# A vision-transformer tower on one core: three reorderings ahead of the expert blocks

## The chip, the cores and the metric

The kernel runs on one core of a Trainium2 chip. The metric is the device time in microseconds (us) from start to end of one execution of the whole program, as the median of several. Lower is better. Engines are named TensorE (PE in the profile), VectorE (DVE), ScalarE (ACT), GpSimd (POOL) and SyncE (SP, which only issues transfers here).

## The reference

64 images of 64x64x3 are cut in 16 patches each, which gives 1024 tokens of 3840 features (the image and four shifted copies). Then:

```
h = layernorm(tokens) * gamma + beta @ W + b                  # 1024 x 192
a = layernorm(h); q, k, v = a @ W_qkv + b                      # attention in groups of 16 tokens
gw = softmax(gelu(v @ W_gp)); group_weight = gw @ gw.T
h = h + (mix of softmax(q k.T * scale * group_weight) and group_weight) @ v @ W_proj + b
x = layernorm(h)
v = clip(x @ v_w + v_b, -3, 3); a = -2 + v - 1j
G = 1 / (d + e - a)       # d, e: the recurrences d = a_i - 1/d over the 16 places, forwards and backwards
probs = softmax(x @ gate_w + gate_b); the best two of E = 8 experts, weights normalised
ffn = sum over the two of  weight * (gelu(x @ w1[e] + b1[e]) @ w2[e] + b2[e])      # 192 -> 768 -> 192
out = h + ffn + bk_scale * (clip([G.real, G.imag]) @ out_w + out_b)
```

## The kernel before

The kernel is written out by hand, one instruction list for each engine, with semaphores between them. What an engine's list holds is done in that order: an instruction that waits holds up all that stand behind it. The 1024 tokens are 8 tiles of 128 rows; most steps are done for two halves of four tiles (f = 0, 1).

**Patches and first norm (up to 54 us).** TensorE multiplies the pixels with the effective weights; VectorE makes h from this (L887), `bn_stats` and `bn_aggr` give mean and variance (L899, L902, L904). ScalarE's `deviation(f, turn)` takes the square root (L590), VectorE the reciprocal and the product with the mean, and ScalarE's `norm_rows` and VectorE (L914) scale two tiles each. TensorE turns the rows (L1320, L1323), ScalarE's `high_rows` copies them out rounded, VectorE takes the remainder, and the products for q, k, v and the groups follow.

**High and low parts.** A product is made exact to float32 by splitting each factor in a rounded high part and the remainder. For the first-layer weights of the experts, tile `w1p`, ScalarE's `high_w1(start, stop)` writes the negative high parts (L604) in the order of the list `HIGHS`, 16 in all, in the gaps of its other work. The low part is the sum of weight and negative high part: for pairs of experts GpSimd issues a copy-and-add transfer, `low_of_pair(g, low, rows)` (L380), after a wait for ScalarE; two thin ones it adds itself (L408). Before and after stand the low parts of the mixed weights (`low_parts`, L366 to L371) and the additions of h and the bias into `hb` (L414). ScalarE's list up to the first copy of q (L653) is: `high_w1(0, 2)`, `mixed_weights()` (last copy L577), `high_w1(2, 4)`, the root of the first half, its `norm_rows`, `high_w1(4, 5)`, `high_rows(0)`, the root of the second half, `high_w1(5, 6)`, `norm_rows` of the second half, `high_w1(6, 8)`.

**Groups' softmax.** ScalarE: Gelu (L661); VectorE: maximum and its subtraction (L937, L938); ScalarE: exponential (L666).

**Gate (85 to 104 us).** After the second norm TensorE makes the gate's logits (products with nine columns, L1448, L1449); VectorE finds the best two experts, and from ranks and prefix sums the tables by which the tokens are sorted in blocks of 128 rows for one expert each: the gather indices `gid`, the number of blocks `nblk`, and the expert of each block. TensorE does idle matmuls in some waits (`idle_work`, L1259).

**Recurrence.** The two recurrences over 16 places are done as a table `grow` of 18 rows in which a step makes row n + 2 from rows n and n + 1: three operations on GpSimd (L453, L454, L456), two on VectorE (L1142, L1143). GpSimd does the first `ON_POOL` = 10 steps, then issues the first gathers of rows (`gather_rows`, L476); VectorE does the other six after its work on the tables. `features()` (twelve small operations, L1149 to L1162) makes the real and imaginary parts from the table and raises `v_feat`, for which SyncE (two small transfers) and GpSimd (the tables of weights, L527) wait.

**Blocks.** For a block TensorE turns the gathered rows (L1502, L1503); ScalarE's `high_x` makes the rounded parts (L755 to L760), VectorE's `low_x(b)` the remainders (L1167, L1168; it waits for ScalarE's second operation). TensorE's up product (L1514 to L1524, five terms for each half of 768; L1523 and L1524 are those that need the remainders), ScalarE's `gelu` (L764), the turn of the hidden rows (L1529), VectorE's copy of these (`take_h`, L1183), and the down product (L1536, 12 matmuls), one block behind the up product. The first two blocks and block 2, into which the weights' tables and the base rows are put, are written out; the rest is a loop with a bound that is read at run time. `middle` (L1208) is VectorE's read of such a bound into a register. VectorE's list at the start of the blocks is: wait for GpSimd's steps, steps 10 to 12, `low_x(0)`, steps 13 to 15, `low_x(1)`, `features()`, `middle`, then `take_h(0)` and so on.

ScalarE's functions come in tables; a change of table is an instruction of its own (ACT_TABLE_LOAD in the profile, with the line of the function that needs it).

## Time and profile before

| | |
|---|---|
| median of 3 runs | 223.41 us (222.92 to 227.79) |
| the profiled execution | 223.47 us |
| its span, first to last instruction | 221.4 us |
| mean granted clock of TensorE | 0.954 of full speed |
| busy: TensorE, VectorE, ScalarE, GpSimd | 196.4, 132.6, 99.8, 99.7 us |

The span is the time on the core's own instructions; 2.07 us of the execution lie around it. TensorE's busy time includes idle matmuls and waits inside the pipeline, so it is not the time it needs. Times of instructions below are counted from the start of the span.

### The profile page before, as it was taken

Reading aid. Unit: us, or ns where it says so; the run is one execution under the profiler, and the core shown is the slowest. Engines: PE = TensorE matmul, PEld = TensorE weight load, DVE = VectorE, ACT = ScalarE, POOL = GpSimd, SP = SyncE. Lnnn points to the kernel's source line nnn. Section 1 sums busy time; section 2 is a strip of 40 time slices with the busy share of each in tenths; the row PEclk is TensorE's granted clock in tenths of the full one; section 3 lists DMA queues with packets and bytes.
Section 4 is the critical chain, followed back from the end, with each engine's and each line's share of the span. In section 5 each row is a group of like instructions: output and inputs, shape, how many; then the busy total and the mean of one; then the engine's idle time right before and its main releaser. Section 6 shows DMA issues by size and latency. Waiting matters only on the chain.

```text
span 221.4 us, 4119 instructions
## 1 busy us (share of the span) xinstructions
PE 196.4 (89%) x1182; PEld 171.6 (77%) x1183; DVE 132.6 (60%) x426; ACT 99.8 (45%) x232; POOL 99.7 (45%) x121
## 2 busy tenths in 40 slices
PE   8899999859999987878787999999999999999830
PEld 8899997338887866733556899999999999999720
DVE  3699997876568887578652743444544444444500
ACT  0645371888998664232461143333433334433300
POOL 5000017549904704187625045566547646553340
PEclk9999999988999999587999999999999999999995
DMA  6999992998789599999210323223121432242100
GB/s 203 306 333 415 306 214 30 284 266 157 141 107 251 99 120 97 335 317 412 91 37 22 107 41 49 44 39 53 39 39 20 53 55 36 37 52 32 18 6 4
DMA packets 14023, 29.15 MB, mean 132 GB/s; under 512 B 2802, under 2 KB 6864, under 8 KB 14009
## 3 DMA queue, kind: packets, MB, share of 16 engines
q1 hardware_dynamic: 8248, 20.16, 29.1%
q0 software_dynamic: 5472, 8.02, 25.2%
q10 hardware_dynamic: 288, 0.79, 0.9%
q8 instruction: 9, 0.15, 0.3%
q14 instruction: 6, 0.04, 0.1%
HBM read 21.42 MB, written 3.54 MB: 113 GB/s over the span
## 4 chain that ended last, share of the span: by engine, by line
PE 48%; DVE 22%; ACT 11%; issue 5%; POOL 5%; DMA 5%; DVEq 0%; SPq 0%; POOLq 0%; ACTq 0%
PE psE L1536 17%; PE psT L1529 5%; DVE early L822 4%; DVE early L816 3%; PE psT L1514 3%; PE psT L1523 3%; PE psT L1520 3%; PE psT L1524 3%; PE psT L1517 3%; DVE early L830 3%; POOL qk L454 2%; DMA attn<-in_mult_w_dram 2%; DVE bn L899 2%; DMA xg<-hn_rows,gid 1%; PE bank L1559 1%
## 5 line engine op out<-in xcount | busy, mean ns | idle before, releaser
L1536 PE MATMUL psE<-attn,qk 128*128 x240 | 43.3, 330 | 2.8 <-DVE qk L1183 2.8
L1536 PEld LDWEIGHTS psE<-attn,qk 128*128 128x128 f32 x240 | 38.5, 190 | 4.1 <-issue 3.3
L764 ACT ACTIVATE qk<-psT 128x384 f32<-128x384 f32 x40 | 19.2, 480 | 45.6 <-PE psT L1529 45.6
L1183 DVE COPY qk<-psT 128x384 f32<-128x384 f32 x40 | 20.4, 553 | 13.1 <-PE psT L1529 12.4
L1282 PE MATMUL psT<-early,X 128*128 128x193 f32 (+1 forms) x128 | 22.2, 327 | 0.0
L1282 PEld LDWEIGHTS psT<-early,X 128*128 128x128 f32 (+1 forms) x128 | 21.1, 190 | 0.0
L1514 PE MATMUL psT<-w1p,xan 128*128 x40 | 17.6, 441 | 0.6 <-ACT xbb L756 0.4
L1167 DVE SCALAR_TENSOR_TENSOR xal<-bank,xan 128x128 fp32r<-128x128 f32 x21 | 6.1, 291 | 17.9 <-ACT xbb L756 17.0
L496 POOL DMA_INDIRECT out_dram<-g_sb,cur x7 | 11.1, 1581 | 11.9 <-DMA out_dram<-bw_sb,cur 3.9
L1529 PE MATMUL psT<-cst,qk 128*128 128x128 f32 x120 | 16.4, 273 | 0.0
L496 POOL DMA_INDIRECT out_dram<-bw_sb,cur x7 | 11.0, 1578 | 11.1 <-DMA out_dram<-g_sb,cur 8.0
L755 ACT ACTIVATE xan<-bank 128x128 fp32r<-128x128 f32 x21 | 5.8, 277 | 21.1 <-PE bank L1503 21.1
L1529 PEld LDWEIGHTS psT<-cst,qk 128*128 128x128 f32 x120 | 14.2, 140 | 0.9 <-issue 0.2
L366 POOL TENSOR_TENSOR qal<-attn,qah 128x384 fp32r<-128x384 f32 x1 | 1.5, 1470 | 28.5 <-ACT qbl L577 28.5
L1517 PE MATMUL psT<-w1p,xah 128*128 x40 | 13.7, 342 | 0.1
L1520 PE MATMUL psT<-w1p,xbh 66*128 x40 | 13.6, 340 | 0.0
L1523 PE MATMUL psT<-w1p,xal 128*128 x40 | 13.6, 340 | 0.0
L1524 PE MATMUL psT<-w1p,xbb 128*128 x40 | 13.4, 336 | 0.0
L476 POOL DMA_INDIRECT xg<-hn_rows,cur x11 | 10.9, 992 | 5.5 <-issue 2.6
L1259 PE MATMUL psT<-offb 128*128 128x512 bf16 x42 | 12.7, 453 | 0.8 <-issue 0.8
L604 ACT ACTIVATE w1p<-w1p 128x768 fp32r<-128x768 f32 x16 | 12.8, 832 | 0.5 <-ACT hn L594 0.5
L476 POOL DMA_INDIRECT xg<-hn_rows,gid x10 | 10.0, 1000 | 6.2 <-PE bank L1503 2.9
(347 smaller groups left out, 453.9 us busy)
## 6 DMA issues: line engine op xcount, KB each, us to landing
attn<-in_w_dram SPq DMA_DIRECT2D x8, 576.0 KB, 14.2
X<-in_pixels_dram SPq DMA_DIRECT2D x6, 512.0 KB, 11.3
w1p<-in_w_dram SPq DMA_DIRECT2D x4, 768.0 KB, 8.6
w1p<-in_w_dram SPq DMA_DIRECT2D x8, 384.0 KB, 9.1
w1p<-w1p POOLq DMA_DIRECT2D x4, 768.0 KB, 8.1
attn<-in_mult_w_dram SPq DMA_DIRECT2D x6, 480.0 KB, 10.6
w1p<-w1p POOLq DMA_DIRECT2D x3, 384.0 KB, 10.0
X<-in_pixels_dram SPq DMA_DIRECT2D x2, 384.0 KB, 8.0
```

What stands on the lines that cost most here:

```text
L476: pool.indirect_dma_start(rows[:, :], None, hn2_rows, bass.IndirectOffsetOnAxis(index, 0)).then_inc(landed, 16)
L496: pool.indirect_dma_start(out, bass.IndirectOffsetOnAxis(index, 0), rows[:, :], None, bounds_check=last_row, oob_is_err=False, compute_op= ...
L764: act.activation(hg.rearrange("p (c n) -> p c n", c=FC)[:, :, rows], (b0, b1)[part][:, 0:FH].rearrange("p (n c) -> p c n", c=FC), ACT.Gelu ...
L1183: dve.tensor_copy(hT[:, 3 * part:3 * part + 3, :].rearrange("p c n -> p (c n)"), (b2k, b3)[part][:, 0:FH]).then_inc(S["v_hgT"], 1)
L1282: pe.matmul(tview[:, t // 2, t % 2, 0:D + 1], X[0:k, c, tok(t)], weff[0:k, c, :], start=(i == 0 and t % 2 == 0), stop=(i == CHUNKS - 1), s ...
L1514: pe.matmul(dst, xan[:, :], piece(AH), start=True, stop=False)
L1517: pe.matmul(dst, xah[:, :], piece(AL), start=False, stop=False)
L1520: pe.matmul(dst, xbh[0:HI + 2, :], piece(BL, HI + 2), start=False, stop=False)
L1523: pe.matmul(dst, xal[:, :], piece(AH), start=False, stop=False)
L1524: pe.matmul(dst, xbb[:, :], piece(BH), start=False, stop=True).then_inc(S[f"pe_up{part}"], 1)
L1529: mm = pe.transpose((b2k, b3)[part][:, (c % 3) * P:(c % 3 + 1) * P], hg[:, c * P:(c + 1) * P], ident)
L1536: mm = pe.matmul(b4[:, 0:D], hT[:, c, :], w2s[:, bass.ds(e * FC + c, 1), :], start=(c == 0), stop=(c == FC - 1))
```

## The change

- ScalarE: the square root of the first half comes in front of the third and fourth rounding of first-layer weights, and the roundings are spread anew: `high_w1(2, 3)` after the first half's rows, `high_w1(3, 5)` before the second half's, `high_w1(5, 8)` after them.
- GpSimd: `low_of_pair(3, AL)` goes in front of the low parts of the mixed weights, `low_of_pair(0, AL)` behind the two thin additions.
- The recurrence's tenth step goes from GpSimd to VectorE.
- ScalarE: one Gelu on a single column (tile `warm`, read by no one) stands behind the last step of the tables, before the blocks.
- VectorE: the read of `middle` goes behind steps 9 to 12, in front of `low_x(0)`; `features()` goes in front of `low_x(1)`.

```diff
--- before.py
+++ after.py
@@ -37,7 +37,7 @@
 ORDER = (0, 6, 1, 7, 2, 3, 4, 5)
 ON_DVE = 4
 WARM = 18
-ON_POOL, AT_FIRST = 10, 6
+ON_POOL, AT_FIRST = 9, 6
 OFF_ACT = 3
 EDGE = 96
 CROWS = [P] * INNER + [EDGE] * 2
@@ -396,11 +396,10 @@
             pool.tensor_tensor(ttmp[:, half[1], :], ttmp[:, half[1], :],
                                bw_sb[:, :].unsqueeze(1).broadcast_to([P, HALF, D]),
                                ALU.add).then_inc(S["p_tt"], 1)
+            low_of_pair(3, AL, P)
             pool.wait_ge(S["v_hnb"], 1)
             low_parts(wga[:, :], wgb[:, :], gah[:, 0:VG], gal[:, 0:VG], gbb[:, 0:VG], gbl[:, 0:VG], "a_g1", "p_g1")
 
-            low_of_pair(3, AL, P)
-            low_of_pair(0, AL, P)
 
             pool.wait_ge(S["v_hnb"], 2)
             for e in THIN_POOL:
@@ -408,6 +407,7 @@
                 pool.tensor_tensor(w1p[0:HI, e, BL, :], w1p[0:HI, e, BL, :], w1p[0:HI, e, BH, :],
                                    ALU.add).then_inc(S["p_lo"], 1)
 
+            low_of_pair(0, AL, P)
             pool.wait_ge(S["s_bpr"], 16)
             pool.wait_ge(S["v_h"], 2)
             for f in range(2):
@@ -629,17 +629,16 @@
 
             high_w1(0, 2)
             mixed_weights()
-            high_w1(2, 4)
             deviation(0, 2)
             act.wait_ge(S["v_nmr"], 1)
             norm_rows(h, 0)
-            high_w1(4, 5)
+            high_w1(2, 3)
             high_rows(0, b7)
             deviation(1, 3)
-            high_w1(5, 6)
+            high_w1(3, 5)
             act.wait_ge(S["v_nmr"], 2)
             norm_rows(h, 1)
-            high_w1(6, 8)
+            high_w1(5, 8)
 
             act.wait_ge(S["v_h"], 2)
             act.wait_ge(S["t_sum"], 1)
@@ -747,6 +746,7 @@
                 act.activation(ohoff[:, r, :], offsq[:, i, :], ACT.Relu, bias=cst[:, C_ONE:C_ONE + 1],
                                scale=-1.0).then_inc(S["a_off"], 1)
 
+            act.activation(warm[:, :], cst[:, C_ONE:C_ONE + 1], ACT.Gelu_apprx_tanh)
             act.wait_ge(S["v_emap"], 1)
             n = act.value_load(nblk[0:1, 0:1], min_val=TOP * TOKENS // P, max_val=EVEN)
 
@@ -1201,11 +1201,12 @@
                 dve.tensor_copy(cur[:, parity:parity + 1], gid[:, bass.ds(b, 1)]).then_inc(S["v_gidx"], 1)
 
             grow_chain(ON_POOL, 13)
+            middle = dve.value_load(nblk[0:1, 3:4], min_val=TOP * TOKENS // P // 2 - 4, max_val=EVEN // 2 - 4)
+
             low_x(0)
             grow_chain(13, PLACES)
+            features()
             low_x(1)
-            features()
-            middle = dve.value_load(nblk[0:1, 3:4], min_val=TOP * TOKENS // P // 2 - 4, max_val=EVEN // 2 - 4)
 
             def take_weights():
 
```

## Rows read from the trace of the kernel before

**Rows 1.** Busy time by stage: stage, length, each engine's busy us, clock, DMA.

```profile
54.00:68.00 14.00, 14.00 (x93) 11.89 (x92) 8.86 (x21) 13.85 (x22) 7.31 (x6) 1.00 0.87 161
...
129.00:206.00 77.00, 77.00 (x498) 74.55 (x498) 36.28 (x107) 29.39 (x97) 43.79 (x34) 1.00 0.28 40
```

**Rows 2.** Timeline, TensorE: start, us, line, out<-in, count, [idle before <-releaser].

```profile
117.46 2.21 PE L1536 MATMUL psE<-attn,qk 128*128 x12 [1.75 <-DVE qk L1183]
...
129.36 0.34 PE L1523 MATMUL psT<-w1p,xal 128*128 x1
...
131.47 2.16 PE L1536 MATMUL psE<-attn,qk 128*128 x12
```

**Rows 3.** Timeline, first norm, VectorE, ScalarE and GpSimd.

```profile
42.95 0.47 DVE L904 TENSOR_SCALAR var<-mv 128x4 f32<-128x4 f32 x1
...
43.24 0.40 ACT L577 ACTIVATE gbl<-wgb 1x241 fp32r<-1x241 f32 x1
...
45.15 0.19 ACT L590 ACTIVATE sd<-var 128x4 f32<-128x4 f32 x1
...
46.64 0.70 POOL L366 TENSOR_TENSOR gal<-wga,gah 128x241 fp32r<-128x241 f32 x1 [3.25 <-DVE hn L914]
...
51.45 0.99 ACT L594 ACTIVATE hn<-attn,nmr,rstd 128x192 f32<-128x192 f32 x2 [0.82 <-DVEq L912]
52.34 1.56 ACT L604 ACTIVATE w1p<-w1p 128x768 fp32r<-128x768 f32 x2
```

**Rows 4.** Timeline, GpSimd, VectorE and ScalarE, 50 to 61 us.

```profile
50.95 1.21 POOL L380 DMA_DIRECT2D w1p<-w1p  x1 [0.30 <-ACT w1p L604]
...
55.95 3.63 POOL L414 TENSOR_TENSOR hb<-attn,bpr 128x768 f32<-128x768 f32 x2
...
58.56 1.24 DVE L938 TENSOR_TENSOR attn<-attn,gred 128x196 f32<-128x196 f32 x1
...
60.75 0.35 ACT L666 ACTIVATE attn<-attn 128x196 f32<-128x196 f32 x1
```

**Rows 5.** Timeline, VectorE, 106 to 117 us.

```profile
106.39 0.26 DVE L1142 TENSOR_TENSOR qk<-qk 128x9 f32<-128x9 f32 x1
...
107.61 0.23 DVE L1143 SCALAR_TENSOR_TENSOR qk<-qk,slope 128x7 f32<-128x7 f32 x1
...
108.98 0.29 DVE L1167 SCALAR_TENSOR_TENSOR xal<-bank,xan 128x128 fp32r<-128x128 f32 x1 [1.14 <-ACT xbb L756]
...
110.71 0.22 DVE L1143 SCALAR_TENSOR_TENSOR qk<-qk,slope 128x4 f32<-128x4 f32 x1
...
112.59 0.29 DVE L1167 SCALAR_TENSOR_TENSOR xal<-bank,xan 128x128 fp32r<-128x128 f32 x1 [1.66 <-ACT xbb L756]
...
113.30 0.18 DVE L1149 COPY qk<-qk 64x32 f32<-64x32 f32 x1
...
116.28 1.02 DVE L1183 COPY qk<-psT 128x384 f32<-128x384 f32 x2 [0.77 <-issue]
```

**Rows 6.** Timeline, GpSimd and ScalarE, 103 to 111 us.

```profile
103.00 0.21 POOL L453 TENSOR_TENSOR qk<-qk 128x10 f32<-128x10 f32 x1
...
104.62 1.11 POOL L476 DMA_INDIRECT xg<-hn_rows,gid  x1 [0.64 <-POOL qk L456]
...
108.43 0.28 ACT L755 ACTIVATE xan<-bank 128x128 fp32r<-128x128 f32 x1 [7.43 <-PE bank L1503]
...
110.37 1.28 ACT L764 ACT_TABLE_LOAD   x1
```

**Rows 7.** Stretches of 1 us, TensorE: length, busy, clock, DMA share, GB/s.

```profile
88.00:89.00 1.00, 0.77 (x6) 0.78 0.84 227
...
117.00:118.00 1.00, 0.54 (x3) 1.00 0.04 4
```

**Rows 8.** The chain that ended last: start, us, what; the gate's products.

```profile
85.30 0.22 PE psT L1449 x2
...
90.20 0.43 PE psT L1449 x2
```

## The prediction

> **What bounds the kernel now.** I read the busy times by stage first, then the chain that ended last, and then, for the two places that the change touches, the instructions in order of time. From 129 us to 206 us TensorE is busy in all of the stretch and every other engine less than half of it [rows 1]. So the loop over blocks is paced by TensorE, nothing in it is edited, and the end moves by exactly as much as the first down product of the loop moves; that is the product at 117.46, which waited 1.75 us for VectorE's copy of the turned hidden rows [rows 2]. Everything before it is a relay of short waits. In its first part ScalarE is the runner: from 54 to 68 us it is busy 13.85 of 14 us [rows 1], so a time saved on ScalarE just before 54 us passes through to 66 us, where VectorE's softmax takes over and carries it on.
>
> **First norm.** After its copies of the mixed weights (43.24 + 0.40 = 43.64) ScalarE rounds two first-layer parts, and only then takes the square root at 45.15, though the variance was there at 42.95 + 0.47 = 43.42 [rows 3]. With the root first it stands at 43.67, 1.48 us earlier, and the normalised rows, their turn on TensorE, the second half of h and its statistics follow by the same 1.48, since each waits for the one before. So the second half's rows can be scaled at 49.97 where they were at 51.45. ScalarE, however, has the same eight roundings to do before the scores' copies: 0.74 to 0.79 us from one to the next (a pair takes 1.56) [rows 3]. The two it had put ahead of the root are now spread: one goes between, one before the second scaling, one after it, so that three and not two follow. The 0.82 us for which ScalarE idled before the second scaling [rows 3] take up the added one, and the third behind it takes back another 0.74 of the 1.48: the gain at the copy of q is 0.74 us, half of what the root gains, and ScalarE's idle time there shrinks to 0.08.
>
> GpSimd has two steps reordered for this. The copy-and-add transfer of pair 3 goes ahead of its low parts of the mixed weights; GpSimd idled 3.25 us before these at 46.64; they may now start 1.48 earlier, and the 1.77 us left cover the issue, 1.21 by the one at 50.95 [rows 3, 4]. This costs nothing. The transfer of pair 0 goes behind the two thin additions, which now end 1.48 earlier, at 54.47. With 0.3 us before its issue and 1.21 for it [rows 4], the additions for hb start at about 56.05 and end at 59.7, where they ended at 55.95 + 3.63 = 59.58. Who is queued behind: VectorE's subtraction of the groups' maximum took 1.24 us at 58.56 and ended 0.22 after hb was done [rows 4]. It would be ready 0.74 earlier, but GpSimd is not. It now ends at 59.95 to 60.0, with ScalarE's exponential due at 60.75 - 0.74 = 60.01 [rows 4]. I put the loss at 0.1 us. Each tenth that the issue takes longer is lost as well. The Trainium skill has a rule for it (SBUF - State Buffer, "Who interferes with whom"): VectorE and GpSimd share one pair of ports, and it is an exclusive lock for a whole instruction, so the loser waits in full. The 1.24 us, which end 0.22 us behind GpSimd's addition, agree. Without such a lock the subtraction would simply come 0.74 earlier, and the loss would be nothing.
>
> First part: 0.74 - 0.1 = **0.65 us** gained, between 0 (a longer issue, or a transfer that takes bandwidth from another's weights) and 0.82.
>
> **Start of the blocks.** The path before the change is ScalarE's table load for Gelu (110.37, 1.28 us), Gelu, the high parts of block 1, VectorE's low parts at 112.59, then the features (113.30 to 116.28 less 0.77 = 115.51), 0.77 us of loading a loop bound into a register, and the copies at 116.28 [rows 5, 6]. After the change VectorE has this list, worked out from its start at 106.39:
>
> The steps of the recurrence: three took from 106.39 to 107.61 + 0.23 = 107.84, so 0.48 each; a fourth makes it 108.34. The register load, which stood behind the features, is next, 0.77, to 109.11. The low parts of block 0 need ScalarE's high ones, on which they began at 108.98 before, so these are there already; with the last three steps took from 108.98 to 110.71 + 0.22 = 110.93, so 1.95, and end at 111.1. The features need 2.21: 113.3. The low parts of block 1 take 0.71 (112.59 to 113.30): 114.0. In this list VectorE waits for no one, where before it idled 1.14 and 1.66 us [rows 5].
>
> TensorE's up product of block 1 then waits in its middle for these low parts until 114.05, where they were there at 113.30. From that matmul to the next down product are 131.47 - 129.36 = 2.11 us in the steady loop, the turn of the hidden rows and the copies among them [rows 2], so the down product stands at 114.05 + 2.11 = 116.16. That is **1.30 us** before 117.46. The wait moved from after the turn to inside the up product, and a piece of TensorE's work (the rest of the second up product, the turn of the next rows) now lies beside the copies.
>
> Ends of this sum: 0.9, if each of VectorE's sections runs some hundredths longer than before, among them the register load right behind a wait; 2.07, if the load is hidden beside the waits as at other engines. I take the row of the load as it was.
>
> **The edits that I cost at nothing.** The tenth step taken from GpSimd (103.00 to 103.98) lets the first gather go about 1 us before 104.62 [rows 6], since its indices are ready by then. The rows then arrive before VectorE reaches their low parts at 109.11 with 0.2 us and more to spare even in the old timing, so the earlier gather buys nothing, and VectorE pays 0.48 us for the step, which is in the sum above. The early Gelu takes its 1.28 us in the 7.43 us that ScalarE idles before 108.43 [rows 6], and removes the load at 110.37. But the high parts of block 1 are wanted by 113.3 and the second Gelu by 114.4. With the load in its place they came at 112.6 (the low parts at 112.59 waited for them) and soon after. So this too is worth nothing as long as the features stand ahead of the low parts: its cover is VectorE's longer list, 0.7 us of it. The features themselves are done 2.2 us earlier; the weights' tables on GpSimd and the two small transfers that wait for them only get more room. The gather of block 3 stands before these on GpSimd's queue and is not delayed by them.
>
> **Sum.** The profiled execution took 223.47 with a span of 221.4, 2.07 around it, and the median of the runs is 223.41, the same. 223.47 - 0.65 - 1.30 = **221.5 us**, 0.9% less. What a measurement of this kernel can tell from no change is about 2%, 4.5 us.
>
> **Rivals.** (1) *Only the blocks' part reaches the end*: the port on GpSimd or a late weight transfer takes the first norm's gain. For: 0.08 us of idle time left on ScalarE, and as little before its exponential. Against: ScalarE's list is otherwise unbroken. 223.47 - 1.30 = 222.2. (2) *The clock helps.* TensorE's granted clock falls to 1.2 GHz from 88.5 us on, and the second half's gate products then take 0.43 us a pair instead of 0.22 [rows 7, 8]. If they come 0.65 us earlier while the fall stays where it is, 0.65 us more of them run at 2.4 GHz and 0.65 is saved again: 220.9; with luck in the recurrence after it, 220.5. The fall need not stay. The Trainium skill (TensorE: Matmul & The Clock Gate, Part 1) says that the activity window is free-running and does not start with the kernel; by that rule the gain differs from run to run and its median is nothing. (3) *Slower: the fall comes before the gate products.* The first half's nine-column products and the eight turns, some 2.4 us from 85 us on, come just before the fall. If the new phase makes it fall at 85 already, they take twice as long: +2.4 against -1.95 is 223.9. It decides once the extra half-rate work on the path is more than 1.95 us. Against it: the same work ran at 2.4 GHz before, and nothing in it changes but the time. (4) *A fall inside the first blocks*: TensorE now idles about 1 us in the up product at 113 to 114. Before, it idled 1.75 us ahead of 117.46 and the clock was still at its full 2.4 GHz afterwards [rows 2, 7], so I give it little; a stretch of 3.2 us, say, at half the rate costs half of it, 1.6, and gives 223.1. (5) *The load of the table isn't moved*, a second one coming at the first Gelu of the blocks: by the list above 221.5 all the same.
>
> **How the numbers follow.** Forecast 0.55 (with rival 5 inside), rival 1 0.15, rival 2 0.12, rival 3 0.08, rival 4 0.06, rest 0.04. The forecast's own ends are 223.47 - 0.82 - 2.07 = 220.6 and 223.47 - 0 - 0.9 = 222.6. The range of 220.3 to 223.3 takes in these, rivals 1, 2 and 4, and leaves out rival 3 and the rest. Faster by over 2% would need under 218.9, beyond every case but a changed clock twice over: 0.03. Slower by over 2% is above 227.9: 0.03.
>
> **What would show it.** In the profile after: the first square root of the norm right behind 43.64; the second scaling waiting 0.1 us and not 0.82; the copy of q 0.7 us earlier; the subtraction at 58 us still long and ending with hb; no table load at the first Gelu of the blocks, and one in ScalarE's long wait before 108; VectorE without idle time from 106.4 minus 0.65 until the low parts of block 1; a wait of about 1 us inside the up product of block 1; the down product 1.9 us earlier. I am wrong if VectorE idles ahead of the first low parts (the gather was on the path after all), if ScalarE waits in 48 to 54 us as long as before, or if the clock falls elsewhere.

## The result, and the profile after

| | before | after |
|---|---|---|
| median over all executions beside the experiments | 226.07 us (121, 222.85 to 232.15) | not run there |
| beside each other on one chip | 226.12 us (20) | 223.44 us (20) |
| ratio, 95% interval | | 0.9926 (0.9897 to 0.9955) |
| the profiled execution, its span | 223.47, 221.4 us | 224.84, 222.8 us |
| its mean granted clock | 0.954 | 0.947 |

By the ratio the change makes the kernel 0.74% faster, with 0.45% to 1.03% as the interval; the two medians lie 2.68 us (1.2%) apart. The forecast was 0.9%. The median of 223.44 lies 0.14 us above the range, though, and 1.94 above the 221.5. The ratios leave out executions well above their kernel's fastest; the medians hold all. The kernel before ran again beside every experiment below. Its median in these 121 executions is 226.07, and only one in eight of them (15) lies at or below the 223.41 from which the prediction started.

The profiled execution after is the slower of the two profiled ones, so the trace has to be read step by step. First the chain at the first norm, in the timeline of ScalarE and GpSimd after (start, us, engine and line, out<-in, idle time before and its releaser), which answers to [rows 3, 4]:

```profile
44.17 0.40 ACT L577 ACTIVATE gbl<-wgb 1x241 fp32r<-1x241 f32 x1
44.59 0.20 ACT L590 ACTIVATE sd<-var 128x4 f32<-128x4 f32 x1
...
49.30 1.56 ACT L604 ACTIVATE w1p<-w1p 128x768 fp32r<-128x768 f32 x2
50.94 0.99 ACT L594 ACTIVATE hn<-attn,nmr,rstd 128x192 f32<-128x192 f32 x2
51.84 2.30 ACT L604 ACTIVATE w1p<-w1p 128x768 fp32r<-128x768 f32 x3
54.04 0.57 ACT L652 ACTIVATE qk<-psT 128x512 f32<-128x512 f32 x1
```

```profile
44.27 1.42 POOL L380 DMA_DIRECT2D w1p<-w1p  x1
46.15 0.70 POOL L366 TENSOR_TENSOR gal<-wga,gah 128x241 fp32r<-128x241 f32 x1 [0.46 <-DVE hn L914]
...
55.39 1.24 POOL L380 DMA_DIRECT2D w1p<-w1p  x1
56.19 4.09 POOL L414 TENSOR_TENSOR hb<-attn,bpr 128x768 f32<-128x768 f32 x2
```

The root stands right behind the last copy; ScalarE has no wait at the second scaling, where it had 0.82 us. The variance ended 0.93 us later than before in this execution, so the starts aren't to be compared with [rows 3], only distances: from the variance's end to the first copy of q it is 9.69 us after and 10.39 before. GpSimd waits 0.46 us before the low parts of the mixed weights. Then VectorE's timeline, which answers to [rows 4, 5]:

```profile
58.79 1.72 DVE L938 TENSOR_TENSOR attn<-attn,gred 128x196 f32<-128x196 f32 x1
...
107.54 0.23 DVE L1134 TENSOR_TENSOR comb<-combt 128x64 f32<-128x64 f32 x1
107.68 0.16 DVE L1142 TENSOR_TENSOR qk<-qk 128x10 f32<-128x10 f32 x1
...
109.28 0.23 DVE L1143 SCALAR_TENSOR_TENSOR qk<-qk,slope 128x7 f32<-128x7 f32 x1
111.62 0.29 DVE L1167 SCALAR_TENSOR_TENSOR xal<-bank,xan 128x128 fp32r<-128x128 f32 x1 [2.11 <-ACT xbb L756]
...
115.66 0.17 DVE L1162 TENSOR_SCALAR z<-z 64x32 f32<-64x32 f32 x1
115.79 0.29 DVE L1167 SCALAR_TENSOR_TENSOR xal<-bank,xan 128x128 fp32r<-128x128 f32 x1
116.09 0.28 DVE L1168 SCALAR_TENSOR_TENSOR xbb<-bank,xbb 64x128 fp32r<-64x128 f32 x1
117.59 1.02 DVE L1183 COPY qk<-psT 128x384 f32<-128x384 f32 x2 [1.22 <-PE psT L1530]
```

The order is the forecast one, and block 1's low parts follow the features with no wait. But there is a wait of 2.11 us ahead of block 0's low parts, where the prediction had none. TensorE, GpSimd and ScalarE show its origin:

```profile
107.42 1.25 PE L1260 MATMUL psT<-offb 128*128 128x512 bf16 x5 [0.73 <-issue]
110.43 0.48 PE L1503 MATMUL bank<-cst,xg 128*128 128x128 f32 x1 [1.75 <-DMA xg<-hn_rows,gid]
...
118.83 2.16 PE L1537 MATMUL psE<-attn,qk 128*128 x12
```

```profile
105.04 1.11 POOL L476 DMA_INDIRECT xg<-hn_rows,gid  x1 [0.94 <-DVE gid L1099]
```

```profile
102.24 1.28 ACT L749 ACT_TABLE_LOAD   x1
...
111.15 0.28 ACT L755 ACTIVATE xan<-bank 128x128 fp32r<-128x128 f32 x1 [7.42 <-PE bank L1504]
```

The first gathered rows came 5.39 us after GpSimd issued their gather, against 3.33 before. They came with the end of another transfer: the load of the second-layer weights `w2s` (SyncE, L335; the profile names the tile `attn`), in eight transfers that wait for the attention's last products and the additions into `hb`. This is what the trace says of the last two of them, with the time from issue to landing:

```profile
L335 SPq DMA_DIRECT2D attn<-in_w_dram x2: 889/906/922, 92.9 to 93.8; - x2
...
DMA to landing us min/median/max: 14.5/15.6/16.7
```

The last, issued at 93.8, landed at 110.5; the turn of the rows is at 110.43. The stretches say the same, and give the clock (length, TensorE's busy time, granted clock, share of the DMA engines, GB/s), which answers to [rows 7]:

```profile
72.00:76.00 4.00, 3.59 (x14) 0.60 0.03 8
...
104.00:106.00 2.00, 2.00 (x6) 0.50 1.04 426
106.00:108.00 2.00, 1.27 (x5) 0.77 0.81 323
108.00:110.00 2.00, 0.67 (x4) 1.00 0.37 134
110.00:112.00 2.00, 1.57 (x8) 0.59 0.02 5
```

Before, the clock was 1.00 from 72 to 76 us and from 106 us on. So this execution has two stretches of half rate (1.2 GHz) that the profiled one before hasn't, one of which falls in the first blocks. From the first copy of q to the first load of second-layer weights it took 28.30 us against 26.65. The two executions differ by 1.37 us at the first down product (118.83 against 117.46) and by as much in the whole (224.84 against 223.47). The distances make it up: 0.93 because the variance came later, -0.70 from there to q, +1.07 from q to the end of `comb`, and +0.07 from there to the down product, where the prediction has -1.30. The half-rate stretch at 72 to 76 us lies in the 1.07; what made the 0.93 is not shown.

### The profile page after: what moved, and what is told of

Its sections match the earlier page's. It is cut to its first block, busy times and chain, and to the rows that moved or that the text cites. A ratio compares the mean times of both kernels' runs of the same rounds, so it can differ in the third digit from the quotient of the medians.

```text
span 222.8 us, 4116 instructions
## 1 busy us (share of the span) xinstructions
PE 198.1 (89%) x1182; PEld 172.1 (77%) x1183; DVE 133.6 (60%) x428; ACT 100.1 (45%) x233; POOL 98.7 (44%) x118
## 4 chain that ended last, share of the span: by engine, by line
PE 56%; DVE 15%; DMA 10%; ACT 9%; issue 4%; SPq 3%; POOL 1%; DVEq 0%; POOLq 0%; ACTq 0%
PE psE L1537 17%; DMA attn<-in_mult_w_dram 6%; PE psT L1530 6%; PE psT L1515 4%; PE psT L1518 3%; PE psT L1521 3%; PE psT L1524 3%; PE psT L1525 3%; DMA xg<-hn_rows,gid 2%; DVE early L822 2%; DVE early L830 2%; DVE early L816 2%; PE bank L1560 1%; DMA out_dram<-g_sb,cur 1%; ACT w1p L604 1%
```

## The experiments

Times are medians with their count, ratios stand against the kernel before on the same chip, as ratio (95% interval). "Distance" is a span between two named instructions of the profiled execution.

**1. Each part alone.** Kernel e1_norm is before with ScalarE's and GpSimd's reordering at the first norm; e2_blocks with VectorE's new order at the blocks; e3_gelu with the early Gelu; e4_nine with nine steps on GpSimd. The edits are hunks of the diff above; that of e2_blocks and e4_nine are these:

```diff
             grow_chain(ON_POOL, 13)
+            middle = dve.value_load(...)
             low_x(0)
             grow_chain(13, PLACES)
-            low_x(1)
             features()
-            middle = dve.value_load(...)
+            low_x(1)
...
-ON_POOL, AT_FIRST = 10, 6
+ON_POOL, AT_FIRST = 9, 6
```

> Only ScalarE's new order of root and roundings and GpSimd's new order of the two transfers. Theory A (ScalarE is the runner up to 66 us, and what it gains there is carried on): the copy of q comes 0.7 us sooner after the variance than before (before: 53.81 - 43.42 = 10.39 us; here 9.7), and the time is 0.65 us lower, ratio 0.997. Rival B (the gathers are queued behind the down weights' transfers, whose start follows the attention and whose end is set by their bytes): the copy of q comes 0.7 sooner just so, but the first gather's landing does not follow, and the ratio is 0.998 to 1.000. Rival C: the earlier copy-and-add transfer of pair 3 takes bandwidth from other weights and the time rises, ratio 1.002 or more.

> Only the read of the loop bound and the features moved on VectorE. Theory A (VectorE's list is the path to the first down product): from the turn of the first block's rows to the first down product 9.51 us before, here 7.7 to 8.2, as ten steps stay on GpSimd; ratio 0.992 to 0.994. Rival B (with the gather late, ScalarE's table load takes over): 8.2 to 8.9 us, ratio 0.995 to 0.998, with the second block's up product waiting for ScalarE's high parts, not for VectorE's low parts. Rival C: no gain, ratio 1.000, if the down product waits for the weights.

> Only the early Gelu on one column. Theory A (as in the forecast, worth nothing in the changed kernel; alone it lets the low parts of block 1 start about 0.6 us sooner, before the features): ratio 0.997, 9.51 us from turn to down product becomes 8.9. Rival B (the load is the path whenever the rows arrive late): its whole 1.28 us, 8.2 us from turn to down product, ratio 0.994. Rival C: the load comes again at the first Gelu of the blocks, ratio 1.000.

> Only the recurrence's tenth step moved from GpSimd to VectorE. Theory A (the first gather is issued 1 us earlier but its landing or VectorE's list is the later thing): between nothing and +0.3 us, ratio 0.999 to 1.002. Rival B (the gather is on the path and its landing follows its issue): 0.5 us to 1 us lower, ratio 0.996 to 0.998. In the trace: issue of the first gather no more than about 0.3 us after the indices are made, where before it was 1.8 us after them; the time from issue to landing longer than the 3.3 us of before if it is pinned by the weights' transfers, 3.3 again if not.

The distances are of one execution of each kernel:

| | median | ratio | variance to q | `comb` to down product |
|---|---|---|---|---|
| before | 226.86 (36) | | 10.39 | 10.99 |
| e1_norm | 225.74 (12) | 0.9948 (0.9889 to 1.0008) | 9.68 | 15.03 |
| e2_blocks | 223.48 (12) | 0.9944 (0.9903 to 0.9986) | 10.56 | 9.98 |
| e3_gelu | 224.97 (12) | 0.9976 (0.9921 to 1.0031) | 10.40 | 9.84 |
| e4_nine | 224.83 (12) | 0.9999 (0.9956 to 1.0043) | 10.39 | 12.67 |

`comb` (L1134) is VectorE's last table step, so the last column is the list of the prediction. Only the blocks' part is told from no change by itself. e2_blocks has 8.17 us from the turn of the first rows to the down product, inside its theory A (7.7 to 8.2), against 9.51 before; e3_gelu has the 8.92 that its theory A named (8.9).

The first norm's distance is best taken from the end of the last copy of the mixed weights (L577 above) to the first copy of q: 9.43 to 9.50 us in all ten traces that have its edit, those of the later experiments among them, and 10.15 to 10.34 in the seven that don't. From the variance the two groups differ as much, but for e8_late_load_b and e9_hold, which have the edit and took 11.81 and 11.55: there the mixed weights' products came some 2 us later than in the others, and the root waits for their copies. The distance at the blocks jumps about, and e1_norm, whose code there is that of before, has 15.03: its rows came late and TensorE's clock was at half rate from 108 to 115 us. The turn of the first rows in e1_norm and in e4_nine:

```profile
108.77 0.47 PE L1500 MATMUL bank<-cst,xg 128*128 128x128 f32 x1 [2.60 <-DMA xg<-hn_rows,gid]
```

```profile
108.82 0.48 PE L1502 MATMUL bank<-cst,xg 128*128 128x128 f32 x1 [1.71 <-DMA xg<-hn_rows,gid]
```

In e4_nine the gather was issued at 103.48, where before issued it at 104.62, and its rows came 0.87 us later than before's. So here an earlier issue didn't bring the rows sooner. The spread called for an account of its own, below.

**2. The tenth step back on GpSimd.** e7_after_ten is after with `ON_POOL = 10`.

> The changed kernel with the tenth recurrence step back on GpSimd. Theory A (the earlier gather buys nothing, the step costs VectorE 0.48 us only where VectorE's list and not the gather is late): the same time as the changed kernel or up to 0.5 us lower, ratio to the kernel before 0.990 to 0.993. Rival B (the gather's issue is on the path): 0.5 to 1 us higher than the changed kernel, ratio 0.995 to 0.998.

224.13 (12), 0.9929 (0.9877 to 0.9982): the ratio of after. The turn waited 1.82 us for the rows (at 108.11), the last weights landed at 107.8. The tenth step's place is worth nothing that can be told, as its theory A had it.

**3. Half the second-layer weights.** e5_half_w2 is after, e6_before_half is before, each with this edit. It leaves out three of the six pieces of each expert's weights, and the down product uses the other three twice.

```diff
-                sp.dma_start(w2s[:, e * FC:(e + 1) * FC, :], w2[e].rearrange(...))
+                sp.dma_start(w2s[:, e * 3:(e + 1) * 3, :], w2[e].rearrange(...)[:, 0:3, :])
...
-                    ... w2s[:, bass.ds(e * FC + c, 1), :] ...
+                    ... w2s[:, bass.ds(e * 3 + c % 3, 1), :] ...
```

> The changed kernel with half of the second-layer weights loaded: three of six pieces of each expert, each used twice by the down product, so that the transfers of this stage carry half the bytes and the number of matmuls stays. Theory A (the first gather is queued behind these transfers; so far 5.3 to 5.4 us from its issue to the turn of its rows when issued at 103 to 105 us, 2.8 when issued at 108): from issue to turn at most 3.3 us, the turn at 4 us or less after the indices (before 5.1, changed 6.3), 13.4 us or less from the indices to the first down product (14.65 and 14.70), fewer half-rate stretches of TensorE after 105 us, and a time below that of the changed kernel by 1 to 3 us. Rival B (the landing is slow for another reason, GpSimd's descriptors or the scattered rows): issue to turn still 3.3 to 5.4, time within 0.5 us of the changed kernel's.

> The kernel before with the same half of the second-layer weights loaded. Against the run above it shows what the change is worth when nothing holds the gathers up. Theory A: issue to turn at most 3.3 us, 14.0 to 14.7 us from the indices to the first down product, as in the profiled execution before, whose gather was quick; below the kernel before by 1 to 3 us in the median; the changed kernel with half the weights lower than this one by 1.5 to 2.3 us. Rival B: the time of the kernel before within 0.5 us. Rival C (the change is worth something only because the gathers come late): no more than 1 us between the two.

e5: 223.05 (12), 0.9936 (0.9887 to 0.9984); e6: 224.08 (12), 0.9950 (0.9907 to 0.9992). The last weights landed at 102.5 and 103.4, as the gather was issued in e5 (102.43) and ahead of it in e6 (106.08), and in neither did the turn wait for the rows: it came 4.24 and 2.79 us after the issue, in e5 right behind TensorE's own idle matmuls, which ran at half rate. In e5 the list took 9.68 us from `comb` to the down product. The prediction's list makes 9.69. The times did not follow theory A, though: it wanted e5 1 to 3 us below after, and the ratio, 0.9936, is that of after; between e5 and e6 it wanted 1.5 to 2.3 us, and the medians are 1.0 apart.

**4. The last weights held back.** The same question without leaving work out: SyncE waits for the first gathered rows before it issues the last three transfers of second-layer weights. e9_hold is after with this edit, e14_hold_before is before with it, e12_hold_ten_b is e9_hold with ten steps on GpSimd, e13_hold_no_norm is that without the first norm's edit, and e15_hold_ten_again repeats e12_hold_ten_b.

```diff
             for e in range(E):
+                if e == E - 3:
+                    sp.wait_ge(S["d_xg0"], 16)
                 sp.dma_start(w2s[:, e * FC:(e + 1) * FC, :],
```

> The changed kernel with the second-layer weights of the last three experts held back until the first gather has landed; they are wanted only by the first down product some 8 us later. Theory A (the backlog of these transfers pins the first gather): issue to turn 2.5 to 3.3 us and not 5.4, turn at 4 us or less after the indices, down product 13.0 to 13.5 us after the indices if the held weights (1.7 MB) are there by then, ratio to the kernel before 0.980 to 0.988. Rival B (other cause of the slow landing): as the changed kernel, 0.992. Rival C (the held weights come too late): the down product waits for them, 15 us or more after the indices, ratio over 0.995.

> The changed kernel with both the last three experts' second-layer weights held until the first gather has landed and the tenth recurrence step back on GpSimd. Theory A (with the gather in time VectorE's list is the path: 9.74 us from comb to the down product in the run with held weights, 9.69 in the forecast; one step less on it is 0.48): 9.2 us from comb to the down product unless TensorE's own queue delays the turn past that, and 0.3 to 0.5 us below the changed kernel at equal clock, ratio to the kernel before 0.988 to 0.992. Rival B (the gather's issue is on the path): higher than the run with held weights and nine steps.

> Held weights, ten steps on GpSimd, the blocks' edits and the early Gelu, but the first norm and GpSimd's order as before the change. Against the next kernel it differs by the first norm's edits alone. Theory A (with the gather unpinned the 0.7 us at the copy of q are carried to the end): the next kernel 0.5 to 0.8 us lower at equal half-rate time of TensorE. Rival B (something else takes it, such as the lock at VectorE's subtraction or the bandwidth): the two within 0.3 us. In the trace: copy of q 10.4 us after the variance, 9.2 us from comb to the down product.

> The kernel before with the last three experts' second-layer weights held until the first gather has landed, nothing else changed. Theory A (the backlog pins the first rows in about half of the executions, 1 to 2 us late, and TensorE's wait for them also brings half-rate time): 0.5 to 1.2 us lower, ratio 0.995 to 0.998; the turn of the first rows 4.6 us after the indices, behind TensorE's idle matmuls and register reads, and 9.5 us from there to the down product. Rival B (held weights come late or disturb the later gathers): ratio 1.000 or more.

> The changed kernel with held weights and the tenth step on GpSimd once more, for more executions than the six of the earlier run. Theory A: 9.2 to 9.3 us from comb to the down product, 0.5 to 0.8 us below the kernel without the first norm's edits at equal half-rate time, ratio to the kernel before 0.985 to 0.991. Rival B: ratio 0.992 as the changed kernel, the 0.986 of six executions being chance.

The distances are again of one execution each; before has 3.33, 9.51 and 10.99, after 5.39, 8.40 and 11.06.

| | median | ratio | gather to turn | turn to down | `comb` to down |
|---|---|---|---|---|---|
| e9_hold | 223.58 (12) | 0.9929 (0.9890 to 0.9969) | 3.49 | 8.99 | 9.74 |
| e12_hold_ten_b | 223.69 (6) | 0.9857 (0.9789 to 0.9924) | 2.84 | 8.53 | 9.31 |
| e15_hold_ten_again | 222.92 (12) | 0.9926 (0.9871 to 0.9981) | 3.74 | 8.17 | 9.85 |
| e13_hold_no_norm | 223.09 (6) | 0.9882 (0.9782 to 0.9983) | 2.84 | 8.52 | 9.32 |
| e14_hold_before | 225.63 (12) | 0.9977 (0.9914 to 1.0040) | 2.82 | 9.50 | 10.46 |

The timelines of TensorE and VectorE in e12_hold_ten_b, the cleanest picture of the new order:

```profile
107.26 0.33 PE L1504 MATMUL bank<-cst,xg 128*128 128x128 f32 x1
...
113.58 0.44 PE L1525 MATMUL psT<-w1p,xal 128*128 x1 [0.82 <-DVE xbb L1169]
...
115.79 2.16 PE L1538 MATMUL psE<-attn,qk 128*128 x12
```

```profile
106.15 0.33 DVE L1135 TENSOR_TENSOR comb<-combt 128x64 f32<-128x64 f32 x1
...
107.59 0.23 DVE L1144 SCALAR_TENSOR_TENSOR qk<-qk,slope 128x7 f32<-128x7 f32 x1
108.79 0.29 DVE L1168 SCALAR_TENSOR_TENSOR xal<-bank,xan 128x128 fp32r<-128x128 f32 x1 [0.97 <-ACT xbh L761]
...
112.87 0.17 DVE L1163 TENSOR_SCALAR z<-z 64x32 f32<-64x32 f32 x1
112.96 0.27 DVE L1168 SCALAR_TENSOR_TENSOR xal<-bank,xan 128x128 fp32r<-128x128 f32 x1
```

Here is the wait inside the up product of block 1 that the prediction named (0.82 us for "about 1 us"), and 0.97 us after the recurrence's steps. That is the register load, although the row puts it down to ScalarE: `low_x(0)` waits for ScalarE's second operation, which was done 0.62 us before it in e12 and 1.08 us before it in e8_late_load_b, and the wait is 0.97 in both.

The hold did bring the rows: SyncE, which waits for them, went on 2.73 to 2.81 us after the gather's issue in all five traces. (In e9 and e15 the turn came later than that, at 3.49 and 3.74, because TensorE was not there yet; in e15 it was still at five idle matmuls, which took 2.31 us at half rate for 1.25 at full.) The held weights landed at 113 to 115 us, and no down product waited for them. And yet the hold gains nothing that the times can tell: e9_hold has the ratio of after where its theory A wanted 0.980 to 0.988, e14_hold_before is at 0.9977 with 1 in its interval, and the 0.9857 of e12's six executions did not come again in e15's twelve.

The traces say why a late turn costs little at first. In the new order turn to down is 8.91 to 8.99 us where the turn came 0.8 us behind the end of `comb` (e8, e9, e10), and 8.14 to 8.22, TensorE's own work, where it came 1.5 us or more behind it (e2, e5, e7, e11, e15; 8.40 in after, at half rate in part). VectorE's list of 9.69 us so covers a turn up to 9.69 - 8.2 = 1.5 us behind `comb`, and what is later than that costs in full: after's turn came 2.66 us behind `comb`, and its distance is 11.06. In the old order there is no such cover: turn to down is 9.50 or 9.51 in before, e6 and e14, whether the turn came 1.48 or 0.95 us behind `comb`.

**5. The table load back at the blocks.** e8_late_load_b is after without the Gelu on `warm`.

```diff
-            act.activation(warm[:, :], cst[:, C_ONE:C_ONE + 1], ACT.Gelu_apprx_tanh)
```

> The changed kernel without the early Gelu, its table load back at the first Gelu of the blocks. Theory A (from the forecast: VectorE's list covers the load): within 0.3 us of the changed kernel; 9.7 us from the end of comb, with which VectorE's list begins, to the first down product. Theory A2 (revised: where the gathered rows arrive late, VectorE has run ahead, and ScalarE's load is on the path): 8.9 to 9.3 us from the turn of these rows to the down product where the changed kernel has 8.2 to 8.4; time 0.3 to 0.9 us above the changed kernel's, ratio 0.995 to 0.997. Rival B: as the kernel before, 1.000.

223.32 (13), 0.9912 (0.9870 to 0.9953), and `comb` to down 9.69. VectorE and TensorE in the profiled execution, from `comb` to the down product, then ScalarE:

```profile
110.94 0.23 DVE L1132 TENSOR_TENSOR comb<-combt 128x64 f32<-128x64 f32 x1
...
113.87 0.29 DVE L1165 SCALAR_TENSOR_TENSOR xal<-bank,xan 128x128 fp32r<-128x128 f32 x1 [0.97 <-ACT xbh L758]
...
118.01 0.27 DVE L1165 SCALAR_TENSOR_TENSOR xal<-bank,xan 128x128 fp32r<-128x128 f32 x1
...
120.86 0.36 PE L1535 MATMUL psE<-attn,qk 128*128 x1
```

```profile
114.30 1.28 ACT L762 ACT_TABLE_LOAD   x1
115.60 0.49 ACT L762 ACTIVATE qk<-psT 128x384 f32<-128x384 f32 x1
116.26 0.28 ACT L753 ACTIVATE xan<-bank 128x128 fp32r<-128x128 f32 x1 [0.17 <-PE bank L1502]
```

The high parts are done at 117.23 and VectorE reaches the low parts at 118.01, so the load is still covered, as it was costed. Theory A2, on late rows, stays untested: the turn came 0.77 us behind `comb` here.

**6. Idle matmuls.** e10_more_idle_b is after with `idle_work(b7, 4)` made 8 and `idle_work(b1, 13)` made 17; e11_less_idle_b has none, 4 and none where after has 4 (b7), 13 (b1) and 8 (b1).

> The changed kernel with four more idle matmuls ahead of the turn of the first norm's rows (8 for 4) and four more ahead of the tables' products (17 for 13). Theory A (the spread between executions is TensorE's time at half rate: 0.33 us of time for each us of it over the executions so far): less half-rate time than the changed kernel's 23 us in the median, and the execution time lower by a third of the difference, 0 to 2 us; the executions stay on the same line of time over half-rate time, shifted by at most 0.5 us. Rival B (the spread has another cause and the clock only goes along with it): half-rate time changes and the line shifts by as much in the other direction. Rival C: the idle matmuls themselves land on the path and the time rises by 0.5 to 2 us at equal clock.

> The changed kernel with fewer idle matmuls: none instead of 4 ahead of the turn of the first norm's rows, 4 instead of 13 ahead of the tables' products, none instead of 8 behind them. Theory A (half-rate time of TensorE is what costs): 5 to 12 us more of it in the median, the time higher by a third of that, 1.5 to 4 us, on the same line. Rival B (the clock does not cost, or the idle matmuls stand on the path): the same time or lower, at a lower clock.

223.97 (12), 0.9947 (0.9897 to 0.9996), and 225.19 (10), 0.9932 (0.9871 to 0.9993). More of them don't help. Fewer raise the half-rate time (defined below) from 23.0 to 35.9 us (median), and the median by 1.75 us; the means differ by 1.0 ± 1.9, which isn't told from nothing. At equal half-rate time e11 lies 3.0 ± 1.1 us below after. The ± here and below are 95% bounds. So its theory A, that the executions stay on the same line, failed: either the added half-rate time cost less than elsewhere, or the idle matmuls that are gone had stood on the path, its rival B. The five idle matmuls of e15 above show that some do.

**7. All executions together.** For each execution there is the span and TensorE's mean granted clock. A clock of 1 - x over a span s is 2xs of time at half rate. Some of the 20 executions of after:

```
time us   span   clock   half-rate time, 2 (1 - clock) span
221.75    219.7  0.963   16.3
222.46    220.4  0.948   22.9
224.84    222.8  0.947   23.6
226.39    224.3  0.934   29.6
228.74    226.7  0.916   38.1
```

In the profiled executions some 7 us of it lie behind TensorE's last matmul and cost nothing. Over all 308 executions of the 17 kernels here, with a constant for each kernel, the time rises by 0.32 us for each us of half rate (standard error 0.01), and what is left scatters by 0.88 us (standard deviation); within 15 of the 17 kernels the correlation is 0.93 to 0.98 (0.88 in e11, 0.65 in e3). So most of what differs from one execution to the next of the same program goes with this clock. That alone doesn't make the clock the cause: a wait that comes late lengthens the time and can also bring the clock down. A fit of before, after and the experiments without idle-matmul edits (286 executions) by parts gives, with 95% bounds:

| part | time | at equal half-rate time | half-rate time |
|---|---|---|---|
| first norm | -0.56 ± 1.00 | +0.57 ± 0.36 | -3.4 ± 2.8 |
| blocks' order | -1.57 ± 1.05 | -1.12 ± 0.37 | -1.4 ± 3.0 |
| early Gelu | -0.41 ± 0.92 | -0.07 ± 0.33 | -1.0 ± 2.6 |
| nine steps | +0.23 ± 0.84 | -0.26 ± 0.30 | +1.5 ± 2.4 |
| hold | -0.24 ± 0.86 | -0.01 ± 0.30 | -0.7 ± 2.4 |
| half the second-layer weights | -1.29 ± 1.04 | -0.77 ± 0.37 | -1.6 ± 3.0 |

The last row can be told from no change; the hold's cannot. Why half the bytes should be worth more than a prompt gather is not shown.

The first norm's row looks odd: a part that shortens its stretch by 0.7 us in every trace costs 0.57 at equal half-rate time. The clock at 48 to 50 us says why. In before, and in e1_norm:

```profile
48.00:50.00 2.00, 2.00 (x7) 1.38 (x6) 1.93 (x10) 1.76 (x5) 1.59 (x3) 0.50 0.99 201
```

```profile
48.00:50.00 2.00, 1.65 (x8) 1.04 (x7) 1.76 (x6) 1.92 (x4) 0.00 (x0) 1.00 1.06 221
```

It is 0.50 to 0.53 in all seven traces without the first-norm edit, and 1.00 in nine of the ten with it (0.84 in e11_less_idle_b, which has fewer idle matmuls). With the edit a stretch of some 3.4 us at half rate disappears; that the earlier root does this by shortening TensorE's idle time ahead of the turns is argued, not shown. ScalarE sets the pace there, and the stretch cost little or nothing: where it was 6.5 us long and not 3.4 (e2_blocks and e6_before_half), the distance to q was longer by 0.1 to 0.2 us. The fit counts it at 0.33 for each us all the same. Taken back out, 0.57 - 0.33 × 3.4 gives -0.55, which is the first column again and no second witness: what the times say of this part is -0.56 ± 1.00, beside the forecast -0.65.

## Why the prediction was wrong

**The step that failed** is the base of the sum: "The profiled execution took 223.47 with a span of 221.4, 2.07 around it, and the median of the runs is 223.41, the same." Three executions stood for the level of the kernel. Its level is 226.07; with one in eight executions that low, three draws have a median of at most 223.41 about one time in twenty (3 × 0.125² × 0.875 + 0.125³ = 0.043). The agreement of profile and median, which the prediction took as a support, was chance: both were low draws. The spread was in view: one of the three runs was at 227.79. The range had a term for each edit and none for this. With 226.07 as the base the same saving of 1.95 gives 224.1; measured is 223.44. So the median fell by more than the forecast said, and that is what kept the miss at 0.14 us beyond the range; the base was off by 2.6.

**First norm, 0.74 at the copy of q: right.** 0.70 in after and 0.71 in e1_norm, and 0.65 to 0.91 between any trace with the edit and any without, by the distance from the last copy. ScalarE's wait at the second scaling went from 0.82 to nothing, for a forecast of 0.08. GpSimd's 1.77 us of cover were enough, with 0.46 left. The loss at VectorE's subtraction was put at 0.1 and was nothing: `hb` ended at 60.28 and the subtraction, stretched from 1.24 to 1.72 us, at 60.51, 0.23 us behind it, as the rule of the Trainium skill that the prediction cited has it. GpSimd was a little quicker than forecast: `hb` ended 15.71 us after the last copy of the mixed weights, where the forecast makes 59.7 - 43.64 = 16.06. From q to the exponential it took 6.94 us in after and in before (54.04 to 60.98, 53.81 to 60.75), so what was gained at q was not lost at the softmax. What reaches the end of it is -0.56 ± 1.00 in the fit; e13_hold_no_norm (223.09 of 6) against e15_hold_ten_again (222.92 of 12) doesn't decide it either. Rival 1 is neither shown nor excluded.

**Blocks, 1.30: right in mechanism, and in size for rows as late as in the trace of before.** The worked-out list was 9.69 us from the end of `comb` (106.47) to the down product. It measured 9.68, 9.69, 9.69 and 9.74 in e5, e8, e10 and e9, where the rows were there in time, and 9.31 with ten steps in e12, where 0.48 less makes 9.21. Some of the hundredths are luck: in e8 the register load made a gap of 0.97 us where the sum has 0.77, and the four steps, the features and block 1's low parts took 0.13, 0.06 and 0.15 less than in the sum, and the rest of the up product and the turn 0.13 more. Before took 10.99, but its turn came 1.48 us behind `comb`; with a turn 0.95 behind it (e6, e14) the old order takes 10.45, and the new one saves 0.8. The fit has -1.57 ± 1.05, and -1.12 ± 0.37 at equal half-rate time. What the sum took for granted behind this product holds: from there to the end it is 103.9 to 104.6 us in 14 of the 17 traces, and more than 106 only in the two in which the clock fell inside the loop.

**What the prediction took for granted:** "The rows then arrive before VectorE reaches their low parts at 109.11 with 0.2 us and more to spare even in the old timing, so the earlier gather buys nothing". In after they arrived at 110.43, in e1 at 108.77, in e4 at 108.82, in e7 at 108.11, always within 0.5 us of the end of the second-layer weights (110.5, 109.0, 109.3, 107.8; before 107.95 and 107.7). The trace of before had it in view: DMA share 0.78 at 104 to 106 us, and the turn at 107.95 releasing on the transfer. The sentence that the earlier gather buys nothing fits the times of e4 (0.9999) and e7, but not for its reason: the rows waited for what was landing. "I am wrong if VectorE idles ahead of the first low parts": it did, 2.11 us, and this cost the profiled execution 11.06 - 9.69 = 1.37 us of its list. Over all executions a prompt gather, by the hold, is worth -0.24 ± 0.86.

**Early Gelu at nothing: right** with the new order (e8). In the old order it shortened turn to down from 9.51 to 8.92 in e3, of which the times show nothing (0.9976).

**Rival 2, the clock.** The prediction held that without a fixed phase the gain "differs from run to run and its median is nothing". Half right: it differs by run, but after has less half-rate time than before, 25.0 against 29.9 us in the mean. Part of this is the 3.4 us at the first norm, which cost next to nothing. At equal half-rate time after lies 0.80 ± 0.38 us below before, in the mean of the times 2.4 ± 1.1; how much of the rest the change brought and how much is chance is not shown. What rival 2 built on did not occur: the fall at the gate didn't stay where it was. It moves with the gate's products, from 87 to 93 us as the first of them stands at 83.7 to 89.3, and the last of them were at half rate in all 17 traces. Rival 4, a fall inside the first blocks, happened in the profiled execution after (0.59 at 110 to 112) and in e1_norm at full length, there with before's order, so it doesn't need the change. Rival 3 did not occur: the first half's gate products began at full rate in all 17 traces. Nor did rival 5: after has its one table load at 102.24 and none at the blocks' first Gelu.

## What to carry to other kernels

Before a prediction leans on a median, set its runs side by side: when one of three stands 2% off, the level is unknown by as much, and a saving of 1% has to be given as a ratio or with that spread in the range. Compute a list's length in instructions and compare it as a distance between two landmarks in each trace; here it came out within 0.1 us, in part by luck, while the total wandered by 3%. And a small transfer that is wanted soon should be read against what else is still landing at the time, not against its own issue.

## What the runs showed of the hardware

**The spread goes with the clock.** Half-rate time runs from 17.8 to 45.1 us over the executions of before alone, of some 220, and the time goes with it by 0.32 us for each us, so by 9 us or 4% between two executions of one program. The Trainium skill (TensorE: Matmul & The Clock Gate, Part 1) says that for modeling the ramp penalty is under 1% of a typical kernel's span. That is said of the warm-up. The stretches here come again and again up to the blocks, 13.6 to 38.0 us of them in a profiled execution, the 7 us behind the last matmul left out.

**What half rate costs depends on who is waited for.** Four places in the traces show it, from all to nothing. In the loop over blocks, where TensorE sets the pace, e11_less_idle_b was at half rate for 6.8 us from 127 us on, and took 107.2 us from the first down product to the end where after took 104.0: half of the stretch. At the mixed weights' products (L1310 to L1314 in e9_hold) pairs take 1.17 and 1.07 us at half rate and 0.67 and 0.62 in e12_hold_ten_b, which makes their end 1.9 us late, and ScalarE waits for it. At the first norm, where ScalarE sets the pace, 3 us more cost 0.1 to 0.2. Behind the last matmul some 7 us cost nothing. So a count of half-rate time compares executions of one program, not two programs.

**A gather lands with the end of the burst ahead of it.** With no weights in flight the turn followed the issue by 2.77 to 2.84 us (e3, e6, e12, e13, e14); where they were still landing in after, e1, e4 and e7, by 4.7 to 5.4, within 0.5 us of the end of the burst, though the gather goes by another queue and is small. The Trainium skill (DMA: Bandwidth & Descriptors, Queues, rings and completion order) says that an engine takes queues in turn by packets; by that alone the gather should come through in the middle of the burst, and the turns at 108.77 and 110.43 speak against it. The same section says that a completion signal comes only after all earlier writes of that DMA engine, across its queues, which would fit. No run here tells whether the rows or only their signal were late.
